# Feed-forward weights cast once into DRAM scratch, then loaded from there by SyncE, in an eight-core attention and gated feed-forward layer

## The chip, the cores and the metric

One Trainium2 chip, all 8 of its cores, each running the same program on its own data. The metric is the device time in microseconds of the slowest core. Cores 0 to 3 work on batch entry 0 and cores 4 to 7 on entry 1; within an entry each core owns every fourth block of 128 query rows, 2048 rows in all. The cores never exchange data.

## What is computed

The reference, cut to what matters (x is 2 x 8192 x 2048, float32):

```python
xn = layernorm(x)
# attention: 16 query heads, 4 key/value heads, head size 128, ternary weights
qkv = xn @ ternary(w_qkv).T
q, k = rope(rms_norm(q)), rope(rms_norm(k))
y = softmax(causal(q k^T / sqrt(128))) v
s = rms_norm(y) @ ternary(w_proj).T
# feed-forward, int8 weights, 2048 -> 8192 -> 2048
gate = silu((xn @ w_gate) * s_gate)
up = (xn @ w_up) * s_up
f = ((gate * up) @ w_down) * s_down
out = x + s * silu(f)
```

## The kernel before

The program is written with explicit instruction streams for each engine, in blocks: inside a `with nc.Block()` each engine has its own list of instructions with semaphore waits, and every engine waits for all others at the end of a block. The order on an engine is the order of the source. DMAs are issued by the queue of the engine in whose stream they stand: SP (SyncE) and POOL (GpSimd) in this version.

**Weight preparation (L159 to L244).** 40 row tiles of w_qkv and w_proj (24 and 16) are loaded and cast by POOL (L175), made ternary by VectorE (L182 to L213, semaphore s_tern), transposed by TensorE (L234) and copied back (L222, L224). The w_qkv part stays in SBUF (wqkvT), the w_proj part goes to the DRAM scratch scr_WpT (L243). POOL may load tile i once tile i-2 is ternary, so the last load is issued while tile 38 is being worked on. ScalarE has nothing to do in this block.

**Phase A1 (L321 to L494), 64 iterations.** Each takes 128 rows of x: SP loads them (L331, two buffers xbuf, free once the normalised copy of two iterations earlier is made), VectorE and ScalarE normalise, TensorE transposes and multiplies with the K and V weights, K is normalised and rotated with tables costab and sintab (L324, L325; the smaller query tables qcostab and qsintab are loaded by L326, L327 and waited for here too, by s_tab). POOL stores V for each iteration (L338, two buffers vstage) and K for every four iterations (L342).

**Phase A2 (L522 to L658), 16 iterations.** The same for the core's own rows, giving queries and the transposed xn, which POOL stores to scr_XnT and scr_Q (L535, L538).

**Phase BC (`_emit_phase_bc`, L809 to L1300).** Four query blocks t of 512 rows, and for each:

- attention over 16 heads (L985 to L1001): scores (L933), softmax pieces on VectorE and ScalarE, transposes of the probabilities (L950), the product with V (L967). The four heads of a key/value group g share one K tile and one V tile in the buffer shC; SP loads them at the start of a group (L825, L826), after the last score product (b_smm) and the last product with V (b_pv, L822) of the group before. K is 512, 1024, 1536 or 2048 KB for t = 0 to 3, V the same. The query load of the group's first head (L836) stands behind them;
- gate and up (L1020 to L1042): 16 output chunks oc. For each, POOL loads 2048 KB of w_gate and 2048 KB of w_up, cast from int8 to bfloat16 on the way (L898, L901), into one of two buffer pairs; from the third chunk on it waits until the chunk two before is multiplied (b_gum);
- down (L1050 to L1075): 16 output chunks hc. TensorE multiplies with the projection chunk (L1056, 16 matmuls), then with the down chunk (L1064, 64 matmuls); ScalarE, VectorE and TensorE combine and transpose the result; VectorE adds x (L1228); SP stores the output (L862). The projection chunk comes by SP (L852, 512 KB of scr_WpT in 256-byte pieces), into one buffer. The down chunk comes by POOL (L911, 2048 KB, cast from int8), into one of two buffers (wdbuf), as soon as the chunk two before is multiplied (b_dmm). x comes by SP (L858).

What sets the order on SP in a down chunk: it waits for b_pmm (projection of the chunk before), issues L852, waits for the chunk before to be read out of its buffer, issues L858, waits for the output of this chunk and issues L862; only then does it come to the next chunk.

## Time and profile before

| | us |
|---|---|
| median of 2 runs | 13908.0 |
| the two runs | 13791.47 and 14024.53 |
| profiled execution, its own time | 13954.24 |
| its span on the slowest core (core 4) | 13952.6 |
| spans of the 8 cores | 13842.5 to 13952.6 |
| TensorE matmul busy on core 4 | 7963.0 |
| VectorE busy on core 4 | 5878.7 |
| ScalarE busy on core 4 | 2258.3 |
| GpSimd busy on core 4 | 461.5 |

The profiled execution's time and its span on core 4 differ by 1.6 us, so nearly nothing lies around the span. All 8 cores do the same amount of work (the causal lengths are rounded to the same chunk counts), which is why their spans agree within 1%. No engine is busy all the time: most of the program is a chain of short instructions that hand over from one engine to the next, and the profile is to be read by stages.

### The profile page before, as it was taken

What the parts mean: (1) busy time and instruction counts of PE and PEld (TensorE: products, weight loads), DVE (VectorE), ACT (ScalarE), POOL (GpSimd) and SP (SyncE); (2) the same over time, 40 slices, a digit from 0 to 9 for tenths busy, and PEclk for the clock granted to TensorE, in tenths of its full rate; (3) what the DMA queues carried; (4) which work ended last, traced back from release to release, by engine and by line L of the source; (5) the groups of instructions that cost most, each with busy time, mean ns of one, the idle gap of its engine ahead of it and who ended that gap; (6) DMA issues with size and microseconds to landing.
All of it is one profiled execution on the core that took longest, in us unless ns stands there. A gap on an engine that the chain in (4) does not pass through costs nothing.

```text
span 13952.6 us, 127831 instructions; the slowest of 8 cores (13842.5 to 13952.6 us)
## 1 busy us (share of the span) xinstructions
PE 7963.0 (57%) x33027; PEld 3445.3 (25%) x33027; DVE 5878.7 (42%) x17260; ACT 2258.3 (16%) x6394; POOL 461.5 (3%) x414
## 2 busy tenths in 40 slices
PE   1144444443488555549755555569655555555975
PEld 1022222221133222224322222234222222222432
DVE  8744444445420045550005556530026566655000
ACT  0011111111110022220002222210012222222000
POOL 0000000000000000000000000000000000000000
PEclk9966666665589765558875555579665555555887
DMA  2311111110058800006880000037850000000588
GB/s 35 72 52 51 52 52 46 43 37 11 16 121 123 87 16 8 15 7 145 108 85 12 11 11 1 17 73 135 80 64 2 14 1 14 1 20 16 133 106 84
DMA packets 1186182, 688.97 MB, mean 49 GB/s; under 512 B 819664, under 2 KB 1159904, under 8 KB 1173728
## 3 DMA queue, kind: packets, MB, share of 16 engines
q0 software_dynamic: 806016, 457.20, 22.3%
q1 hardware_dynamic: 379488, 223.59, 7.2%
q8 instruction: 321, 5.26, 0.2%
q14 instruction: 357, 2.92, 0.1%
HBM read 441.66 MB, written 58.72 MB: 36 GB/s over the span
## 4 chain that ended last, share of the span: by engine, by line
PE 38%; DVE 17%; issue 7%; DMA 6%; ACT 6%; DVEq 2%; SPq 0%; ACTq 0%; POOL 0%; POOLq 0%
PE b_tp L950 7%; PE b_acc L1064 7%; PE b_pss L1028 6%; PE b_pss L1037 6%; PE b_acc L967 5%; ACT b_P L1256 5%; DVE b_ncm L1114 5%; DMA b_S<-scr_WpT 5%; DVE b_PT L1149 4%; DVE b_P L1133 4%; PE b_acc L1056 3%; PE b_pss L933 2%; DMA b_q<-scr_Q 1%; DVE b_pss L1111 1%; DVEq L1137 0%
## 5 line engine op out<-in xcount | busy, mean ns | idle before, releaser
L950 PE MATMUL b_tp<-idb,b_P 128*128 128x128 bf16 x8704 | 1504.7, 264 | 1729.5 <-DVEq L1138 1232.1
L1256 ACT ACTIVATE b_P<-b_pss,b_ncm 128x512 bf16<-128x512 f32 x2176 | 1475.8, 684 | 4398.0 <-DVE b_ncm L1114 4388.6
L1114 DVE TENSOR_REDUCE b_ncm<-b_pss 128x1 f32<-128x512 f32 x2176 | 1445.7, 688 | 982.7 <-PE b_pss L933 956.6
L933 PE MATMUL b_pss<-b_shC,b_q 128*128 128x512 bf16 x2176 | 1191.6, 558 | 1168.4 <-ACT b_P L1256 866.9
L1149 DVE COPY b_PT<-b_tp 128x256 bf16<-128x256 bf16 x4352 | 1223.3, 292 | 967.3 <-PE b_tp L950 909.5
L950 PEld LDWEIGHTS b_tp<-idb,b_P 128*128 128x128 bf16 x8704 | 906.7, 104 | 2411.4 <-issue 2234.6
L1205 DVE SCALAR_TENSOR_TENSOR b_PT<-b_pss,su_col,b_gts 128x512 bf16<-128x512 f32 x256 | 192.3, 751 | 1776.4 <-PE b_pss L1040 1776.4
L1056 PE MATMUL b_acc<-b_shB,b_S 128*128 128x512 bf16 x960 | 352.3, 547 | 721.2 <-DMA b_S<-scr_WpT 721.2
L933 PEld LDWEIGHTS b_pss<-b_shC,b_q 128*128 128x128 bf16 x2176 | 224.6, 103 | 2060.5 <-issue 2043.4
L967 PE MATMUL b_acc<-b_PT,b_shC 128*128 128x512 bf16 x2496 | 680.4, 442 | 8.9 <-DVE b_PT L1149 3.3
L1133 DVE TENSOR_SCALAR b_P<-b_P,b_sct 128x512 bf16<-128x512 bf16 x2176 | 594.6, 348 | 22.1 <-issue 2.7
L463 PE MATMUL a_tp<-idb,a_xn 128*128 128x128 bf16 x1024 | 176.1, 264 | 678.0 <-ACT a_xn L437 663.4
L1028 PE MATMUL b_pss<-b_xnT,b_shB 128*128 128x512 bf16 x1920 | 474.3, 404 | 68.6 <-DMA b_shC<-w_up 68.6
L1217 DVE COPY b_q<-b_acc 128x512 f32<-128x512 f32 x64 | 44.3, 692 | 1055.1 <-PE b_acc L1058 1055.1
L1064 PE MATMUL b_acc<-b_PT,b_S 128*128 128x512 bf16 x2016 | 464.2, 393 | 37.3 <-DVE b_q L1217 37.3
L1064 PE MATMUL b_acc<-b_PT,b_P 128*128 128x512 bf16 x2016 | 459.4, 391 | 37.6 <-DVE b_q L1217 37.6
L1220 DVE TENSOR_TENSOR b_gts<-b_gts,b_q 128x512 f32<-128x512 f32 x64 | 44.3, 692 | 1028.6 <-ACT b_gts L1299 1028.6
L1037 PE MATMUL b_pss<-b_xnT,b_shC 128*128 128x512 bf16 x1920 | 464.3, 397 | 0.0
L1037 PE MATMUL b_pss<-b_xnT,b_S 128*128 128x512 bf16 x1920 | 463.3, 397 | 0.0
L1028 PE MATMUL b_pss<-b_xnT,b_shC 128*128 128x512 bf16 x1920 | 462.9, 396 | 0.0
L1289 ACT ACTIVATE b_gts<-b_pss,sg_col 128x512 f32<-128x512 f32 x256 | 175.9, 687 | 1680.2 <-PE b_pss L1031 1680.2
L1256 ACT ACTIVATION_READ_ACCUMULATOR b_P<-b_pss,b_ncm 128x1 f32 x2176 | 424.3, 195 | 0.0
(185 smaller groups left out, 7355.4 us busy)
## 6 DMA issues: line engine op xcount, KB each, us to landing
a_x<-xb SPq DMA_DIRECT2D x64, 1024.0 KB, 5.5
b_shB<-w_gate POOLq DMA_DIRECT2D x32, 2048.0 KB, 9.7
b_shC<-w_up POOLq DMA_DIRECT2D x32, 2048.0 KB, 14.6
b_shC<-w_gate POOLq DMA_DIRECT2D x32, 2048.0 KB, 9.7
b_S<-w_up POOLq DMA_DIRECT2D x32, 2048.0 KB, 14.6
b_S<-w_down POOLq DMA_DIRECT2D x32, 2048.0 KB, 18.1
b_P<-w_down POOLq DMA_DIRECT2D x32, 2048.0 KB, 18.0
b_S<-scr_WpT SPq DMA_DIRECT2D x64, 512.0 KB, 10.5
```

The source lines that it names most:

```text
L933: t_.matmul(ps_s[idx % 3][:], qsb2[:, 512 * (hidx % 2) + 128 * qs:512 * (hidx % 2) + 128 * (qs + 1)], Ksb[:, 512 * kc:512 * (kc + 1)], sta ...
L950: t_.transpose(tp_slot(idx), Pb[:, 128 * j:128 * (j + 1)], idb[:]).then_inc(b_ptp, 1)
L967: t_.matmul(ps_acc[:], Vtile(ks), PTtile(ks), start=(ks == 0), stop=False)
L1028: t_.matmul(ps_s[0][:], wgbuf[oc % 2][:, 512 * c + 128 * osub:512 * c + 128 * (osub + 1)], xn3(c), start=(c == 0), stop=False)
L1037: t_.matmul(ps_s[1][:], wubuf[oc % 2][:, 512 * c + 128 * osub:512 * c + 128 * (osub + 1)], xn3(c), start=(c == 0), stop=False)
L1056: t_.matmul(ps_acc[:], wpof_b[:, 128 * c:128 * (c + 1)], yrTt(c), start=(c == 0), stop=False)
L1064: t_.matmul(ps_acc[:], wdbuf[hc % 2][:, 128 * osub:128 * (osub + 1)], fuseTt(osub), start=(osub == 0), stop=False)
L1114: v.reduce_max(ncm[:, par + kc:par + kc + 1], ps_s[idx % 3][:], axis=AXX, negate=True).then_inc(b_cm, 1)
L1133: v.tensor_scalar(Pb[:, 512 * kc:512 * (kc + 1)], Pb[:, 512 * kc:512 * (kc + 1)], sct[:, par + kc:par + kc + 1], None, ALU.mult)
L1149: v.tensor_copy(PT3[:, 2 * j2:2 * j2 + 2, 128 * qs:128 * (qs + 1)], tp_pair(idx)).then_inc(b_ptev, 1)
L1205: v.scalar_tensor_tensor(fuseTt(o), ps_s[1][:], su_col[:, o:o + 1], sil[:], ALU.mult, ALU.mult).then_inc(b_fu, 1)
L1256: s.activation(Pb[:, 512 * kc:512 * (kc + 1)], ps_s[idx % 3][:], AF.Exp, bias=ncm[:, par + kc:par + kc + 1], scale=1.0, accum_out=dens[:, ...
```

## The change

Every weight of the feed-forward part is cast to bfloat16 once, in the weight preparation block, and kept in three DRAM scratch tensors of 16 x 128 x 8192 (scr_WG, scr_WU, scr_WD), laid out as the SBUF tiles that are wanted later. POOL loads a tile with the cast and ScalarE's queue stores it, 48 tiles through one SBUF buffer. In phase BC the weights are loaded from these tensors, by SP. To make room in SBUF some buffers of phase A are put on top of others, the query tables are loaded into the key tables at the start of phase A2, and the stores of V and K in phase A1 go to SP. The K load of a group no longer waits for the last product with V of the group before; the V load still does.

```diff
+        rp_stage_t = wqkv_scope.enter_context(nc.sbuf_tensor("p0_rp0", [128, 8192], BF16))
+        rp_stage = [rp_stage_t, rp_stage_t]
...
+            def rp_src(c):
+                if c < 16:
+                    return w_gate[:, 512 * c:512 * (c + 1)].rearrange("(a p) o -> p a o", p=128)
+                if c < 32:
+                    return w_up[:, 512 * (c - 16):512 * (c - 15)].rearrange("(a p) o -> p a o", p=128)
+                return w_down[:, 128 * (c - 32):128 * (c - 31)].rearrange("(n p) h -> p n h", p=128)
...
                         g.dma_start(wbb[i % 2][:], wtile_src(i)).then_inc(s_wld[i % 2], 16)
+                    for c in range(48):
+                        if c >= 1:
+                            g.wait_ge(s_rpst[(c - 1) % 2], 16 * ((c - 1) // 2 + 1))
+                        nfree = 16 if c < 32 else 64
+                        g.dma_start(rp_stage[c % 2][:].rearrange("p (a o) -> p a o", a=nfree),
+                                    rp_src(c)).then_inc(s_rpld[c % 2], 16)
+
+                @blk.scalar
+                def _(s):
+                    for c in range(48):
+                        s.wait_ge(s_rpld[c % 2], 16 * (c // 2 + 1))
+                        s.dma_start(rp_dst(c), rp_stage[c % 2][:]).then_inc(s_rpst[c % 2], 16)
...
-            sq_scr = asb("a_sqscr", [128, 512], F32)
+            sq_scr = rt2[:, 1536:2048]
-            qcostab = asb("a_qcos", [128, 1024], F32)
-            qsintab = asb("a_qsin", [128, 1024], F32)
+            qcostab = costab[:, 0:1024]
+            qsintab = sintab[:, 0:1024]
-            qtst = asb("a_qtst", [128, 2048], BF16)
+            qtst = ktst
...
@@ phase A1, SP; the same stores leave POOL @@
-                    sync.dma_start(qcostab[:], rope_co.rearrange("(a p) d -> p a d", p=128)).then_inc(s_tab, 16)
-                    sync.dma_start(qsintab[:], rope_so.rearrange("(a p) d -> p a d", p=128)).then_inc(s_tab, 16)
                     for i in range(NIT):
...
                         sync.dma_start(xbuf[i % 2][:], xb[128 * i:128 * (i + 1), :]).then_inc(s_ax[i % 2], 16)
+                        if A1LVL >= 3 and i >= 1:
+                            sync.wait_ge(s_vc, i)
+                            sync.dma_start(scr_V[128 * (i - 1):128 * i, :],
+                                           vstage[(i - 1) % 2][:]).then_inc(s_vsp[(i - 1) % 2], 16)
+                        if A1LVL >= 4 and i % 4 == 0 and i > 0:
+                            sync.wait_ge(s_ev, 20 * i)
                             for hd in range(4):
+                                sync.dma_start(scr_K[hd][:, 128 * (i - 4):128 * i],
+                                               ktst[:, 512 * hd:512 * (hd + 1)]).then_inc(s_ksp, 16)
...
@@ phase A2, SP, ahead of the loads of x @@
+                    sync.dma_start(qcostab, rope_co.rearrange("(a p) d -> p a d", p=128)).then_inc(s_tab, 16)
+                    sync.dma_start(qsintab, rope_so.rearrange("(a p) d -> p a d", p=128)).then_inc(s_tab, 16)
...
@@ phase BC, SP, start of a group @@
                             sync.wait_ge(b_smm, head_smm_end[prev_last])
+                        sync.dma_start(Ksb[:, 0:kvt], scr_K[g][:, 0:kvt]).then_inc(b_kv, 16)
+                        if gi > 0:
                             if 2 <= BCLVL < 11:
-                                sync.wait_ge(b_pv, prev_last + 1)
+                                sync.wait_ge(b_pv, 4 * gi)
...
-                        sync.dma_start(Ksb[:, 0:kvt], scr_K[g][:, 0:kvt]).then_inc(b_kv, 16)
                         sync.dma_start(shC[:, 8192:16384].rearrange("p (n d) -> p n d", d=128)[:, 0:kvt // 128, :],
...
@@ phase BC, SP, gate, up and down; the same waits and the loads from w_gate, w_up, w_down leave POOL @@
+                    sync.wait_ge(b_ptp, trYR_end(t))
+                    sync.wait_ge(b_pv, 16 * (t + 1))
...
+                    for oc in range(16):
+                        if oc >= 2:
+                            sync.wait_ge(b_gum, 128 * t + 8 * (oc - 1))
+                        gidx = 16 * t + oc
+                        sync.dma_start(wgbuf[oc % 2], scr_WG[oc]).then_inc(b_wg2[gidx % 2], 16)
+                        sync.dma_start(wubuf[oc % 2], scr_WU[oc]).then_inc(b_wg2[gidx % 2], 16)
+                    sync.wait_ge(b_ptp, trP_end(16 * t + 15))
                     for hc in range(16):
...
                         pidx = 16 * t + hc
+                        if pidx >= 2:
+                            sync.wait_ge(b_dmm, pidx - 1)
+                        sync.dma_start(wdbuf[hc % 2], scr_WD[hc]).then_inc(b_wd2[pidx % 2], 16)
                         sync.wait_ge(b_gum, 128 * (t + 1))
                         if pidx >= 1:
                             sync.wait_ge(b_pmm, pidx)
```

How the order moves, at the three places that matter. First POOL's queue at the end of the weight preparation; p_wb is the tile buffer of the ternary weights, s_tern counts finished tiles, p_rp is the new buffer. Before:

```order
L175 DMA p_wb<-w_qkv 128x2048 [waits s_tern] x22
L175 DMA p_wb<-w_proj 128x2048 [waits s_tern] x16
L169 UNCONDITIONAL_BRANCH
L333 UNCONDITIONAL_BRANCH [waits barrier_Pool_Activation_PE_DVE_SP_gather]
L338 DMA scr_V<-a_vst 128x512 [waits s_vc] x4
```

and now:

```order
L196 DMA p_wb<-w_proj 128x2048 [waits s_tern] x16
L201 DMA p_rp<-w_gate 128x16x512
L201 DMA p_rp<-w_gate 128x16x512 [waits s_rpst0]
L201 DMA p_rp<-w_gate 128x16x512 [waits s_rpst1]
...
L201 DMA p_rp<-w_down 128x64x128 [waits s_rpst0]
L190 UNCONDITIONAL_BRANCH
```

48 loads stand between the last ternary tile and the branch that ends the block, and each but the first waits for a store of ScalarE's queue. That queue, which held nothing here, now has 48 stores (L208), each waiting for a load:

```order
L204 UNCONDITIONAL_BRANCH [waits barrier_Pool_Activation_PE_DVE_SP_release]
L208 DMA scr_WG<-p_rp 128x8192 [waits s_rpld0]
L208 DMA scr_WG<-p_rp 128x8192 [waits s_rpld1]
...
L208 DMA scr_WD<-p_rp 128x8192 [waits s_rpld1]
L190 UNCONDITIONAL_BRANCH
```

Second, SP's queue in the down part of a query block. b_S and b_P hold the two down buffers, b_S also the projection chunk. Before:

```order
L862 DMA out_own<-b_ost 128x4x128 [waits b_ptev]
L852 DMA b_S<-scr_WpT 128x16x128 [waits b_gum,b_pmm]
L858 DMA b_xr<-x_own 128x4x128 [waits b_ptev]
```

and now:

```order
L925 DMA out_own<-b_ost 128x4x128 [waits b_ptev]
L911 DMA b_S<-scr_WD 128x8192 [waits b_dmm]
L915 DMA b_S<-scr_WpT 128x16x128 [waits b_gum,b_pmm]
L921 DMA b_xr<-x_own 128x4x128 [waits b_ptev]
L925 DMA out_own<-b_ost 128x4x128 [waits b_ptev]
L911 DMA b_P<-scr_WD 128x8192 [waits b_dmm]
```

The down load of a chunk stands behind the output store of the chunk before and ahead of its own projection load, in one queue; on POOL it stood alone and ran a chunk ahead.

Third, SP's queue at the start of a key/value group (b_shC holds K and V). Before:

```order
L825 DMA b_shC<-scr_K 128x2048 [waits b_smm,b_pv]
L826 DMA b_shC<-scr_V 128x16x128
```

and now:

```order
L867 DMA b_shC<-scr_K 128x4096 [waits b_smm]
L873 DMA b_shC<-scr_V 128x32x128 [waits b_pv]
```

The wait for b_pv has moved from the K load to the V load (the pieces shown are of two query blocks, hence the sizes).

## Rows read from the trace of the kernel before

**Rows 1.** Cores view: spans and granted clock of all cores.

```profile
core 0: 13850.8 us, clock 0.687
...
core 4: 13952.6 us, clock 0.682
```

**Rows 2.** Windows: us, each engine's busy (instructions), granted clock, DMA share, GB/s.

```profile
core 4: us, PE busy (x) PEld busy (x) DVE busy (x) ACT busy (x) POOL busy (x), PEclk, DMA share, GB/s
0.00:655.00 655.00, 109.21 (x643) 67.03 (x643) 559.96 (x2364) 0.00 (x0) 22.58 (x50) 1.00 0.28 46
655.00:2341.00 1686.00, 794.75 (x3328) 357.21 (x3328) 791.43 (x2432) 272.38 (x833) 68.87 (x128) 0.68 0.16 53
3931.00:4376.00 445.00, 444.16 (x2048) 200.84 (x2048) 47.33 (x63) 45.26 (x65) 37.50 (x30) 0.99 0.77 151
4376.00:4941.00 565.00, 327.08 (x1345) 139.59 (x1344) 35.09 (x65) 10.99 (x16) 41.19 (x17) 0.79 0.81 82
```

**Rows 3.** Waits of TensorE: waiter, released by, us in total, times, longest.

```profile
PE b_acc L1056 <- DMA b_S<-scr_WpT: 721.2, 64, 13.5
PE b_pss L933 <- DMA b_q<-scr_Q: 220.5, 16, 19.9
PE b_pss L1028 <- DMA b_shC<-w_up: 68.6, 4, 17.3
```

**Rows 4.** Timeline of POOL and SP: end of the weight preparation, start of A1.

```profile
615.58 0.53 POOL L175 DMA_DIRECT2D p_wb<-w_proj  x1 [15.56 <-DVE p_wt L213]
...
602.56 47.85 SPq L243 DMA_DIRECT2D scr_WpT<-p_wpst  x4
654.62 0.80 SPq L324 DMA_DIRECT2D a_cos<-rope_c  x1
```

**Rows 5.** DMA issues: form, count, KB each, median us from issue to landing.

```profile
a_x<-xb SPq DMA_DIRECT2D x64, 1024.0 KB, 5.5
b_shB<-w_gate POOLq DMA_DIRECT2D x32, 2048.0 KB, 9.7
b_shC<-w_up POOLq DMA_DIRECT2D x32, 2048.0 KB, 14.6
b_S<-w_down POOLq DMA_DIRECT2D x32, 2048.0 KB, 18.1
scr_V<-a_vst POOLq DMA_DIRECT2D x64, 128.0 KB, 2.0
scr_XnT<-a_xnT POOLq DMA_DIRECT2D x16, 512.0 KB, 4.8
```

**Rows 6.** DMA issues between 4340 and 4376 us.

```profile
b_P<-w_down POOLq DMA_DIRECT2D x1, 2048.0 KB, 14.3
```

**Rows 7.** DMA issues between 12200 and 12260 us, a group start with t = 3.

```profile
b_shC<-scr_K SPq DMA_DIRECT2D x1, 2048.0 KB, 8.1
b_shC<-scr_V SPq DMA_DIRECT2D x1, 2048.0 KB, 17.3
```

**Rows 8.** Timeline of SP at the first group: start, us, line.

```profile
3161.46 0.33 SPq L825 DMA_DIRECT2D b_shC<-scr_K  x1
3161.84 0.43 SPq L826 DMA_DIRECT2D b_shC<-scr_V  x1
```

**Rows 9.** Timeline of down chunk 1 of the first query block, with idle before.

```profile
4403.31 2.75 POOL L911 DMA_DIRECT2D b_S<-w_down  x1 [53.38 <-PE b_acc L1066]
...
4405.89 0.38 SPq L862 DMA_DIRECT2D out_own<-b_ost  x1
4406.42 0.41 SPq L852 DMA_DIRECT2D b_S<-scr_WpT  x1
...
4417.62 5.03 PE L1056 MATMUL b_acc<-b_shB,b_S 128*128 128x512 bf16 x15 [12.42 <-DMA b_S<-scr_WpT]
...
4424.06 13.76 PE L1064 MATMUL b_acc<-b_PT,b_P 128*128 128x512 bf16 x63 [1.19 <-DVE b_q L1217]
```

**Rows 10.** Timeline of down chunk 15, the block's last.

```profile
4911.74 0.40 SPq L852 DMA_DIRECT2D b_S<-scr_WpT  x1
...
4916.62 4.71 PE L1056 MATMUL b_acc<-b_shB,b_S 128*128 128x512 bf16 x15 [6.10 <-DMA b_S<-scr_WpT]
```

**Rows 11.** The projection load (L852), all 64, in us.

```profile
DMA to landing us min/median/max: 4.3/10.5/11.6
```

More of the change, by code:

```diff
@@ L57, in build_program @@
     scr_WpT = nc.dram_tensor("scr_WpT", [16, 128, D], BF16, kind=sk).ap()
+    scr_WG = nc.dram_tensor("scr_WG", [16, 128, 8192], BF16, kind="Internal").ap()
+    scr_WU = nc.dram_tensor("scr_WU", [16, 128, 8192], BF16, kind="Internal").ap()
+    scr_WD = nc.dram_tensor("scr_WD", [16, 128, 8192], BF16, kind="Internal").ap()
     root = ExitStack()
@@ L153, in build_program, with rp_dst @@
                    for i in range(4)]
+            s_rpld = [sem("s_rpld0"), sem("s_rpld1")]
+            s_rpst = [sem("s_rpst0"), sem("s_rpst1")]
+            def rp_src(c):
[4 more added lines that the diff above has]
+                return w_down[:, 128 * (c - 32):128 * (c - 31)].rearrange("(n p) h -> p n h", p=128)
+            def rp_dst(c):
+                if c < 16:
+                    return scr_WG[c]
+                if c < 32:
+                    return scr_WU[c - 16]
+                return scr_WD[c - 32]
             s_wld = [sem("s_wld0"), sem("s_wld1")]
@@ L331, in _ @@
                         sync.dma_start(xbuf[i % 2][:], xb[128 * i:128 * (i + 1), :]).then_inc(s_ax[i % 2], 16)
-                @blk.gpsimd
-                def _(g):
-                    for i in range(NIT):
-                        if A1LVL >= 3:
-                            g.wait_ge(s_vc, i + 1)
-                            g.dma_start(scr_V[128 * i:128 * (i + 1), :], vstage[i % 2][:]).then_inc(s_vsp[i % 2], 16)
-                        if A1LVL >= 4 and i % 4 == 3:
-                            g.wait_ge(s_ev, 20 * (i + 1))
-                            for hd in range(4):
-                                g.dma_start(scr_K[hd][:, 128 * (i - 3):128 * (i + 1)],
-                                            ktst[:, 512 * hd:512 * (hd + 1)]).then_inc(s_ksp, 16)
+                        if A1LVL >= 3 and i >= 1:
[4 more added lines that the diff above has]
+                            sync.wait_ge(s_ev, 20 * i)
+                            for hd in range(4):
+                                sync.dma_start(scr_K[hd][:, 128 * (i - 4):128 * i],
+                                               ktst[:, 512 * hd:512 * (hd + 1)]).then_inc(s_ksp, 16)
+                    if A1LVL >= 3:
+                        sync.wait_ge(s_vc, NIT)
+                        sync.dma_start(scr_V[128 * (NIT - 1):128 * NIT, :],
+                                       vstage[(NIT - 1) % 2][:]).then_inc(s_vsp[(NIT - 1) % 2], 16)
+                    if A1LVL >= 4:
+                        sync.wait_ge(s_ev, 20 * NIT)
+                        for hd in range(4):
+                            sync.dma_start(scr_K[hd][:, 128 * (NIT - 4):128 * NIT],
+                                           ktst[:, 512 * hd:512 * (hd + 1)]).then_inc(s_ksp, 16)
                 @blk.vector
@@ L348, in _ @@
                         if i == 0:
-                            v.wait_ge(s_tab, 64)
+                            v.wait_ge(s_tab, 32)
                         v.wait_ge(s_ax[i % 2], 16 * (i // 2 + 1))
@@ L542, in _ @@
                     for m in range(NM2):
+                        if m == 0:
+                            v.wait_ge(s_tab, 64)
                         v.wait_ge(s_ax2[m % 2], 16 * (m // 2 + 1))
@@ L665, in _ @@
                     sync.wait_ge(s_p0sp, 16 * NPT)
+                    sync.wait_ge(s_rpst[0], 16 * 24)
+                    sync.wait_ge(s_rpst[1], 16 * 24)
         wqkv_scope.close()
@@ L682, in _emit_phase_bc @@
     scr_XnT, scr_WpT = env["scr_XnT"], env["scr_WpT"]
+    scr_WG, scr_WU, scr_WD = env["scr_WG"], env["scr_WU"], env["scr_WD"]
     w_gate, w_up, w_down = env["w_gate"], env["w_up"], env["w_down"]
```

48 lines of the change are left out of this document (13 added, 35 removed).

## The prediction

> **What bounds the kernel now.** I first read the spans of the cores [rows 1]: all within 1%, so core 4 stands for all. Then the stretches [rows 2], because the change touches four stages with different limits. In the weight preparation (0 to 655 us) VectorE is busy 560 of 655 us, ScalarE has no instruction at all, and the block ends with its slowest engine. Phase A1 (655 to 2341) takes 1686 / 64 = 26.3 us an iteration, with no engine busy even half of it. In the gate and up part (3931 to 4376) TensorE is busy 444.2 of 445 us at clock 0.99, which is its level of 2.4 GHz: the weight loads are entirely hidden there. The down part (4376 to 4941) is 565 us for 16 chunks, 35.3 each, with TensorE busy 327.
>
> Third, what TensorE waits for among DMAs [rows 3]. There are three such waits: for the projection chunk, 721.2 us in 64 times; for the query load behind K and V, 220.5 in 16; for the first gate and up pair of each query block, 68.6 in 4. The reader is to see what is missing: no wait for w_down or for a later gate chunk. The casts on the way cost TensorE at most these 68.6 us directly. So the loads that the change replaces give little; the question is what the 48 conversions cost where they are put.
>
> **1. The conversions, the large term.** Before, POOL issues its last tile at 615.58, VectorE finishes, the last scr_WpT store goes out at about 650, and A1's first load is issued at 654.62 [rows 4]. Now POOL goes on at 616.1 with 48 load and store pairs. There is one buffer, so load c+1 waits until store c has landed, and store c waits for load c: nothing overlaps. The block's end waits for POOL and ScalarE, and all of A1 stands behind it.
>
> - A gate or up tile. The load of w_gate is the same transfer as today and lands in 9.7 us [rows 5]; w_up's 14.6 is queued behind it, which gives 14.6 + 1.1 - 9.7 = 6.0 us as the rate of one without its fixed part, so 9.7 is the price of one alone.
> - A down tile. Its median is 18.1 beside other traffic [rows 5]; the one issued in the gate part, with nothing beside it, took 14.3 [rows 6]. I take 14.3.
> - The store: 2048 KB from 128 rows of 16 KB, a shape no store has before. The nearest row is the mirror transfer, the K load of t = 3, 8.1 us [rows 7]. A 512 KB store in 256-byte pieces took 4.8 [rows 5], against 4.3 for the load of that shape at its shortest [rows 11], so I add 0.5: 8.6. Bounds: 4.8 (no quicker than a quarter of the bytes) and 4 x 4.8 = 19.2 (all at that store's pace).
> - Two handovers by semaphore, 0.2 each (an estimate; TensorE, waiting for the projection chunk, and SP, behind VectorE, react within that).
>
> A cycle is 9.7 + 8.6 + 0.4 = 18.7 us for 32 tiles, 598, and 14.3 + 8.6 + 0.4 = 23.3 for 16, 373; together 971. The last store isn't waited for: 962. The chain ends at 616 + 962 = 1578, and A1's first load comes there instead of at 654.6: **+923 us**. Only the first 38 us lie beside VectorE's work. With the store's bounds, (4.8 - 8.6) x 47 = -179 and (19.2 - 8.6) x 47 = +498.
>
> The Trainium skill (page "DMA: Bandwidth & Descriptors", section "Anatomy of one DMA — SWDGE (gpsimd) path") prices a DMA at 2.0 us plus its bytes at 436 GB/s. For 2 MB that is 6.8 us, where the K row has 8.1: measurement and page differ, and the row is used. By the page's figure for the store the term would be an estimated 85 us smaller.
>
> **2. The down part.** Today the POOL load of a later down chunk goes out 3 us ahead of the projection load (4403.31 and 4406.42) [rows 9], and the two share the DMA engines: the projection load takes 10.5 in the median but 4.3 at its shortest [rows 11]. At hc = 15, where no down load is beside it, TensorE starts 4.9 us after the issue [rows 10], not 11.2 as in chunk 1 [rows 9]. Now the down load stands just ahead of it in the same queue. K and V show what that does: K lands after 8.1, V, issued 0.4 later [rows 8] in 256-byte pieces, after 17.3, so V adds 9.6 for 2048 KB [rows 7], and a quarter of it, 2.4, for 512 KB. The projection chunk lands 8.1 + 2.4 = 10.5 after the down load's issue, and the output store ahead of both adds about 1: 11.5, where 11.2 passes today between the issue and the start of TensorE [rows 9]. That is +0.3, say 0.4 with the second issue, for 14 chunks of a block (chunk 0 has its down load early in both). Chunk 15 pays 11.5 - 4.9 = 6.6. Sum: 4 x (14 x 0.4 + 6.6) = **+49 us**. Bounds: below, the down load costs the projection nothing and it lands in 4.3, 56 x (4.3 - 10.5) = -347; above, the down load is as slow as today's 18.1 and the projection lands 2.4 behind it, 60 x 10 = +600. The down chunk itself, landed ahead of the projection, is never waited for. Queued behind SP's waits are only the projection and x loads of the same chunk; x is needed some 30 us later.
>
> The Trainium skill (same page, section "Queues, rings and completion order") has each DMA engine go round between queues but take one queue's work in ring order. That speaks against the move: a small load is no longer served beside the large one but behind it. The row for today's pair (10.5) and the sum for the new order (about 11) come out almost alike, so it would change the part by under 1 us a chunk.
>
> **3. Gate and up.** Only the first pair of each query block is seen. Now 8.1 + 5.7 (a further 2 MB, by the K row less about 2.4 of start-up) = 13.8, against 14.6 + 1.1 = 15.7 today: -2 x 4 = **-9 us**, bounds 0 and -68.6. The other 60 pairs need 14 us in chunks of 445 / 16 = 27.8 us: hidden. What covers them is the TensorE time of a chunk; they would show only if a pair took twice as long.
>
> **4. K ahead of V.** The K load now runs under the last product with V. TensorE's wait (13.8 in the mean) loses K's share: about 5.4 at 2048 KB (8.1 less start-up, plus its issue), 4.1, 2.9 and 1.6 at the smaller ones, for the three group changes inside each block: 3 x 14.0 = **-42 us**. At a block's start both loads are issued together as before. Bounds: 0, and 12 x 8.1 = -97.
>
> **5. Phase A.** V and K stores on SP stand between loads of x. The load for iteration i+1 is now issued when iteration i-1 ends, a whole 26 us before its use; it lands in 5.5, a V store in 2.0 [rows 5]. Cost 0; without that cover it would be at most 64 x 5.5 = 352 us. The query tables leave the start of A1 and appear at the start of A2, about 5 us each way: 0. The shared scratch buffers add no wait.
>
> **Sum.** 923 + 49 - 9 - 42 = +921 on the profiled 13954.2: 14875. That execution was 46 us above the median of the runs shown, which differ by 233 among themselves; I lean a little towards the median and predict **14860 us**, 6.8% over 13908.
>
> **Rivals.**
> - *Slow stores.* If the store runs at the pace of the 256-byte stores, 19.2, term 1 grows by 498: about 15360. For it: no large store exists in the trace, and all eight cores now write at once. Against: the load of the same shape has 16 KB rows and is over twice as fast per byte as V's in small pieces. 9%.
> - *The down load blocks the projection.* Its place is L915 behind L911; price up to 10 us in each of 60 chunks: about 15430. For it: the down load has lost its head start of a whole chunk. Against: K lands in 8.1, not 18.1. 6%.
> - *Not slower.* The one mechanism: the conversion cycle is set by rates alone. Load 6.0 (the up row less the gate row) plus the lower store bound 4.8 gives 10.8 x 48 = 518, less the 38 covered: +480; and the down load, out of POOL's queue, leaves the projection load at 4.3: -347. With -42 and -9 that is +82, 14036, the same within 2%. It decides from a cycle of about (278 + 398 + 38) / 48 = 14.9 us with the full gain in the down part. Against: 9.7 for the gate load alone is a row, not a guess. 2%.
> - *The conversions don't delay A1.* They would if the block didn't wait for POOL; but A1's first row stands behind the last store today. Then about 13950. 1%.
>
> **How the numbers follow.** The forecast has 82%. Its own spread is the store (8 to 11 us for most outcomes), the down part (-1 to +3 us a chunk) and the 233 us between the two runs. The range 14650 to 15200 holds nearly all of it and leaves the slow cases above outside. A measurement here tells about 2% from no change. Slower by over 2%: 0.96; within 2%: 0.03; faster: 0.01.
>
> **What would show it.** In the changed kernel's windows TensorE should be idle for some 920 us after 655, with POOL issuing a load every 18.7 and then 23.3 us; a store row of 8 to 9 us; the wait on the projection chunk 721 plus about 49; the query wait near 180; and the gate part at 445 a block as now. I am wrong if the store lands in over 12 us, if the cycle isn't load plus store, or if the wait on the projection chunk doubles or disappears.

## The result, and the profile after

The changed kernel takes 14741.86 us (median of 11 runs, 14648.75 to 15012.74), the kernel before 14007.4 (10 runs, 13790.73 to 14230.14). Compared over the executions in which neither half of the chip ran at a lowered clock, the ratio is 1.0648, with a 95% interval of 1.0585 to 1.071, slower by 6.5%, while the two medians over all runs give 1.052. The forecast was 14860, 14650 to 15200, slower.

First the stages, because the total mixes terms of both signs. The table is worked out from the issue times of a few DMAs in the two profiled executions (the first table load of A1, the first x_own load, the first K load, gate load, projection load and last output of each query block), as the mean over cores 0, 2, 4 and 6, in us:

| stage | before | after | difference | forecast |
|---|---|---|---|---|
| start to A1's first load | 655 | 1506 | +851 | +923 |
| A1 | 1686 | 1681 | -5 | -5 |
| A2 | 820 | 827 | +7 | +5 |
| attention, four blocks | 6541 | 6486 | -55 | -42 |
| gate and up, four blocks | 1937 | 1868 | -69 | -9 |
| down, four blocks | 2257 | 2238 | -19 | +49 |

The sum, +710 us, is 5.1% of this pair of executions, which lie 720 us apart (13952.6 and 14672.7 on their slowest cores). The profiled execution of the kernel before is 164 us above its quickest run (13790.73), which is one reason why this pair shows less than 6.5%. The difference in gate and up is almost all clock, not work: of the 16 blocks on these four cores eight took over 470 us before and three after, and the median block is 466.3 before and 460.9 after. In the long ones the granted clock is 0.81 to 0.96 over the block, in the others 0.98; I call the others quiet. More on that at the end.

The windows of core 0, after (the columns are those of [rows 2]):

```profile
0.00:655.00 655.00, 109.16 (x643) 67.18 (x643) 560.43 (x2364) 0.00 (x0) 24.82 (x52) 1.00 0.30 58
655.00:1506.00 851.00, 0.00 (x0) 0.00 (x0) 0.00 (x0) 0.00 (x0) 78.17 (x46) 1.00 1.20 224
1512.00:3192.00 1680.00, 770.78 (x3264) 357.25 (x3328) 791.53 (x2432) 272.37 (x833) 0.00 (x0) 0.68 0.16 54
```

The first row is the weight preparation as it was in [rows 2], with the same 2364 VectorE instructions. The second row is new: 851 us in which TensorE, VectorE and ScalarE execute nothing. The third is A1, in the same time as before.

The timeline of POOL on core 0 at the start of that gap, and in its down tiles:

```profile
617.13 1.17 POOL L201 DMA_DIRECT2D p_rp<-w_gate  x1
639.23 1.15 POOL L201 DMA_DIRECT2D p_rp<-w_gate  x1 [20.94 <-DMA scr_WG<-p_rp]
656.72 1.14 POOL L201 DMA_DIRECT2D p_rp<-w_gate  x1 [16.34 <-DMA scr_WG<-p_rp]
673.57 1.14 POOL L201 DMA_DIRECT2D p_rp<-w_gate  x1 [15.71 <-DMA scr_WG<-p_rp]
...
1253.36 2.74 POOL L201 DMA_DIRECT2D p_rp<-w_down  x1 [18.72 <-DMA scr_WD<-p_rp]
1274.81 2.75 POOL L201 DMA_DIRECT2D p_rp<-w_down  x1 [18.70 <-DMA scr_WD<-p_rp]
```

Each load waits for the store before it. The cycle is 17.2 us for gate and up tiles, 21.2 to 23.0 for down tiles (22.0 in the mean); forecast were 18.7 and 23.3.

The DMA issues after (form, count, KB each, median us to landing), to be read against [rows 5 to 7] and [rows 11]:

```profile
p_rp<-w_gate POOLq DMA_DIRECT2D x16, 2048.0 KB, 10.0
scr_WG<-p_rp ACTq DMA_DIRECT2D x16, 2048.0 KB, 6.3
p_rp<-w_down POOLq DMA_DIRECT2D x16, 2048.0 KB, 14.3
scr_WD<-p_rp ACTq DMA_DIRECT2D x16, 2048.0 KB, 6.8
b_shB<-scr_WG SPq DMA_DIRECT2D x32, 2048.0 KB, 7.8
b_S<-scr_WD SPq DMA_DIRECT2D x32, 2048.0 KB, 8.0
b_S<-scr_WpT SPq DMA_DIRECT2D x64, 512.0 KB, 9.7
b_shC<-scr_K SPq DMA_DIRECT2D x4, 2048.0 KB, 8.0
b_shC<-scr_V SPq DMA_DIRECT2D x4, 2048.0 KB, 11.7
```

And what TensorE waits for among DMAs, which answers to [rows 3]:

```profile
PE b_acc L1092 <- DMA b_S<-scr_WpT: 737.1, 64, 13.7
PE b_pss L969 <- DMA b_q<-scr_Q: 170.9, 16, 20.2
PE b_pss L1064 <- DMA b_shC<-scr_WU: 60.5, 4, 16.2
```

These are the waits of core 0, those of [rows 3] are core 4's. As the mean over cores 0, 2, 4 and 6, the wait on the projection chunk went from 724.4 to 734.1 us, 10 longer; the query wait is 49 shorter and the first gate and up pairs 8 shorter. Of the weights that the change moved only the first gate and up pair of a block is in either list: TensorE waits for none of the others, before or after. So the change pays 851 us for loads that TensorE had waited for directly for at most 69. What the down load costs indirectly, by slowing the projection load, the list doesn't name; e4 and e6 show it.

### The profile page after: what moved, and what is told of

It reads as the page before. It is cut to its first block, busy times and chain, and to the rows that moved or that the text cites. A ratio compares the mean times of both kernels' runs of the same rounds, so it can differ in the third digit from the quotient of the medians.

```text
span 14672.7 us, 127436 instructions; the slowest of 8 cores (14563.9 to 14672.7 us)
## 1 busy us (share of the span) xinstructions
PE 7725.8 (53%) x32438; PEld 3428.8 (23%) x33027; DVE 5878.0 (40%) x17260; ACT 2257.1 (15%) x6394; POOL 150.9 (1%) x142
## 4 chain that ended last, share of the span: by engine, by line
PE 35%; DVE 17%; issue 8%; DMA 5%; ACT 5%; DVEq 2%; SPq 0%; another core or an unknown queue 0%; ACTq 0%
PE b_tp L986 7%; PE b_acc L1100 6%; PE b_pss L1073 6%; PE b_pss L1064 6%; DVE b_ncm L1150 5%; PE b_acc L1003 5%; DMA b_S<-scr_WpT 4%; ACT b_P L1292 4%; DVE b_PT L1185 4%; DVE b_P L1169 4%; PE b_acc L1092 2%; PE b_pss L969 2%; DVE b_pss L1147 1%; DMA b_q<-scr_Q 1%; DVEq L1173 0%
## 5 line engine op out<-in xcount | busy, mean ns | idle before, releaser
L969 PE MATMUL b_pss<-b_shC,b_q 128*128 128x512 bf16 x2031 | 1111.4, 557 | 1195.4 <-ACT b_P L1292 955.8
L1092 PE MATMUL b_acc<-b_shB,b_S 128*128 128x512 bf16 x936 | 339.5, 539 | 738.0 <-DMA b_S<-scr_WpT 737.1
L1169 DVE TENSOR_SCALAR b_P<-b_P,b_sct 128x512 bf16<-128x512 bf16 x2176 | 594.8, 348 | 21.2 <-issue 1.5
L392 DVE TENSOR_REDUCE a_xsum<-a_x 128x1 f32<-128x2048 f32 x64 | 145.7, 2276 | 890.5 <-DMA a_x<-xb 890.5
L1064 PE MATMUL b_pss<-b_xnT,b_shB 128*128 128x512 bf16 x1876 | 459.0, 397 | 62.7 <-DMA b_shC<-scr_WU 60.5
L501 PEld LDWEIGHTS a_tp<-idb,a_xn 128*128 128x128 bf16 x1024 | 106.6, 104 | 1596.6 <-issue 1569.1
## 6 DMA issues: line engine op xcount, KB each, us to landing
b_shC<-scr_WU SPq DMA_DIRECT2D x32, 2048.0 KB, 12.4
b_S<-scr_WU SPq DMA_DIRECT2D x32, 2048.0 KB, 12.6
```

The source lines that it names most:

```text
L501: t.transpose(tp[(n - 1) % 4][:, 0:128], xn[:, 128 * g:128 * (g + 1)], idb[:]).then_inc(s_tp, 1)
L969: t_.matmul(ps_s[idx % 3][:], qsb2[:, 512 * (hidx % 2) + 128 * qs:512 * (hidx % 2) + 128 * (qs + 1)], Ksb[:, 512 * kc:512 * (kc + 1)], sta ...
L1064: t_.matmul(ps_s[0][:], wgbuf[oc % 2][:, 512 * c + 128 * osub:512 * c + 128 * (osub + 1)], xn3(c), start=(c == 0), stop=False)
L1092: t_.matmul(ps_acc[:], wpof_b[:, 128 * c:128 * (c + 1)], yrTt(c), start=(c == 0), stop=False)
L1169: v.tensor_scalar(Pb[:, 512 * kc:512 * (kc + 1)], Pb[:, 512 * kc:512 * (kc + 1)], sct[:, par + kc:par + kc + 1], None, ALU.mult)
```

## The experiments

My theory was that the loss is the serial conversion chain and nothing else, and that the gains and small losses of phase BC are matters of place in SP's queue. Eight kernels; the stages given below are again means over cores 0, 2, 4 and 6 of the profiled execution. Beside e1 to e4 the kernel before took 14241.55 us (7 runs, 14067.38 to 14321.11), beside e5 to e8, on another chip, 13968.46 (13 runs, 13784.27 to 14269.55).

**e1: the conversions alone, added to the kernel before.**

```diff
+            rp_stage_t = p0sb("p0_rp0", [128, 8192], BF16)
+            rp_stage = [rp_stage_t, rp_stage_t]
...
+                    for c in range(48):
+                        if c >= 1:
+                            g.wait_ge(s_rpst[(c - 1) % 2], 16 * ((c - 1) // 2 + 1))
+                        g.dma_start(rp_stage[c % 2][:]..., rp_src(c)).then_inc(s_rpld[c % 2], 16)
+                @blk.scalar
+                def _(s):
+                    for c in range(48):
+                        s.wait_ge(s_rpld[c % 2], 16 * (c // 2 + 1))
+                        s.dma_start(rp_dst(c), rp_stage[c % 2][:]).then_inc(s_rpst[c % 2], 16)
...
                 sync.wait_ge(s_p0sp, 16 * 16)
+                sync.wait_ge(s_rpst[0], 16 * 24)
+                sync.wait_ge(s_rpst[1], 16 * 24)
```

> The kernel before with the 48 conversions alone (one buffer, same chain), its result unused; phase BC still loads from w_gate, w_up and w_down by POOL. Theory (the loss is the serial chain at the block's end, and nothing else in the change costs): A1's first load moves from 655 to about 1505 us (+850), plus about 6 for the last store, which this kernel waits for; the time is +855, 6.2% over before, and every later stage is as before. Rival 1 (part of the loss comes from the weight loads on SP in the down part): this kernel is slower by clearly less than the change is. Rival 2 (chain hidden behind A1): under +100.

A1's first load came at 1513 us (+858), A1 took 1683, attention 6545, gate and up 1940, down 2293: the later stages as before, within the scatter of the clock. The waits in phase BC are those of [rows 3]:

```profile
PE b_acc L1092 <- DMA b_S<-scr_WpT: 723.9, 64, 13.4
PE b_pss L969 <- DMA b_q<-scr_Q: 219.9, 16, 21.0
```

The median was 14919.82 us (5 runs, 14884.87 to 15036.45), 678 above the kernel before beside it, where 855 were expected; both scatter by 150 to 250 us, so the stage, +858, is the evidence and not the total. By it the chain alone costs as much as, and a little more than, the whole change does; rivals 1 and 2 fall. This is the direct proof of the large term.

**e2: K ahead of V, alone, in the kernel before.**

```diff
                             sync.wait_ge(b_smm, head_smm_end[prev_last])
+                        sync.dma_start(Ksb[:, 0:kvt], scr_K[g][:, 0:kvt]).then_inc(b_kv, 16)
+                        if gi > 0:
+                            sync.wait_ge(b_pv, prev_last + 1)
-                            if 2 <= BCLVL < 11:
-                                sync.wait_ge(b_pv, prev_last + 1)
-                        sync.dma_start(Ksb[:, 0:kvt], scr_K[g][:, 0:kvt]).then_inc(b_kv, 16)
```

> The kernel before with the K load of a group issued ahead of the wait for the last product with V, and nothing else. Theory: TensorE's wait for the query load falls from 220.5 us to about 170 as in the changed kernel, attention shortens by about 50 us on every core (6541 to 6490), the whole by 0.3%, which the timed rounds can hardly tell from nothing. Rival (the shorter attention of the changed kernel came from V and K stores or from less DMA traffic): attention stays at about 6541.

Attention took 6492 us (the four cores 6483 to 6498), 49 less than before, and the wait is the changed kernel's:

```profile
PE b_pss L931 <- DMA b_q<-scr_Q: 171.4, 16, 21.0
```

The theory holds: 49 of the 55 us that attention gained come from this one move. The median of the four timed runs was 14093.5, that of the kernel before beside them 14241.55 (7 runs); those differ by more than the move can give, so the stage is the evidence and not the total.

**e3: two staging buffers in the changed kernel.**

```diff
-        rp_stage_t = wqkv_scope.enter_context(nc.sbuf_tensor("p0_rp0", [128, 8192], BF16))
-        rp_stage = [rp_stage_t, rp_stage_t]
+            rp_stage = [p0sb(f"p0_rp{i}", [128, 8192], BF16) for i in range(2)]
...
-                        if c >= 1:
-                            g.wait_ge(s_rpst[(c - 1) % 2], 16 * ((c - 1) // 2 + 1))
+                        if c >= 2:
+                            g.wait_ge(s_rpst[c % 2], 16 * (c // 2))
```

> The changed kernel with two staging buffers, so that load c+1 runs beside store c. Theory (cycle was load plus store only because of the one buffer; the DMA engines carry both): cycle falls from 17.0 to about 11 for gate and up tiles and from 21.8 to about 16 for down tiles, the chain from 890 to 32 x 11 + 16 x 16 = 610, A1 starts near 1235 and the time falls by about 270 us against the changed kernel. Rival (reads and writes are carried side by side, the load alone is the limit): cycle 9.7 and 14.3, or even 6 and 11.5 with loads back to back, A1 starts at 1000 to 1150. Rival (engines are saturated by one stream already and the two slow each other fully): cycle stays near 16.

A1's first load came at 1295 us, 211 earlier than in the changed kernel, where 270 were expected. POOL on core 4, in the down tiles (start, us, engine, line, idle before):

```profile
1079.30 2.75 POOL L200 DMA_DIRECT2D p_rp<-w_down  x1 [14.00 <-issue]
1096.02 2.74 POOL L200 DMA_DIRECT2D p_rp<-w_down  x1 [13.97 <-issue]
1112.75 2.75 POOL L200 DMA_DIRECT2D p_rp<-w_down  x1 [14.00 <-issue]
```

These come every 16.7 us, no store named any longer before them, and on the slowest core the load lands in 16.6: in the down tiles the load alone sets the pace, as the first rival has it, but more slowly than its 14.3. The first 32 tiles take 13.0 us each (615.93 to 1031.40), where 11 were expected. There POOL still waits for stores (371 us in 30 times on core 4), and on the slowest core the gate load now lands in 12.6 us in the median instead of 10.0 and its store in 12.7 instead of 6.3, each beside the other. So the one buffer was what made the cycle a sum, and part of the overlap is lost again because load and store slow each other. In these tiles neither rival fits: the cycle is far over 9.7, let alone 6, and under 16. The median of two runs was 14664.21 us.

**e4: down loads behind the projection load, a chunk ahead, in the changed kernel.**

```diff
-                        if pidx >= 2:
-                            sync.wait_ge(b_dmm, pidx - 1)
-                        sync.dma_start(wdbuf[hc % 2], scr_WD[hc]).then_inc(b_wd2[pidx % 2], 16)
+                        if hc == 0:
...
                         sync.dma_start(wpof_b.rearrange("h (c o) -> h c o", c=16), ...
+                        if hc < 15:
+                            if pidx >= 1:
+                                sync.wait_ge(b_dmm, pidx)
+                            sync.dma_start(wdbuf[(hc + 1) % 2],
+                                           scr_WD[hc + 1]).then_inc(b_wd2[(pidx + 1) % 2], 16)
```

> The changed kernel with each down load moved behind the projection load of the chunk before it on SP, a chunk ahead of its use. Theory (in the down part TensorE waits for the projection chunk because 2 MB of down weights stand ahead of it in the queue): the projection load lands in about 4.5 us as in chunk 15 before, TensorE's wait falls from 737 to about 350, the four down parts from 2238 to about 1860 in all (the matmuls behind a shorter idle are less often at the lower clock). Rival (the projection load in 256-byte pieces is slow by itself): the wait stays above 650.

```profile
PE b_acc L1098 <- DMA b_S<-scr_WpT: 393.9, 64, 6.9
...
b_S<-scr_WpT SPq DMA_DIRECT2D x64, 512.0 KB, 4.6
```

The first row is TensorE's wait, the second the projection load's landing: 4.6 us where the changed kernel has 9.7. The wait fell by 343 us on core 0 (344 in the mean of the four), the down parts by 271 to 1967, where 1860 were expected. What the wait gave, a lower clock took back in part. Eight blocks took 474 to 478 us at a granted clock of 0.85, against a median of 559 at 0.80 in the changed kernel: 83 each, or 332 for four. The other eight, on all four cores, took 492 to 528 at 0.73 to 0.81. So the expected 378 wasn't reached even where the clock held. The rival (the projection load is slow by itself) falls. The median of four runs was 14603.69 us.

**e5: two buffers, and the conversions spread over the weight preparation.**

```diff
+                    cnext = 0
                     for i in range(NT0):
                         if i >= 2:
                             g.wait_ge(s_tern, i - 1)
                         g.dma_start(wbb[i % 2][:], wtile_src(i)).then_inc(s_wld[i % 2], 16)
+                        ncv = (2 if i % 4 == 3 and i < 36 else 1) if i >= 1 else 0
+                        for c in range(cnext, min(48, cnext + ncv)):
+                            if c >= 2:
+                                g.wait_ge(s_rpst[c % 2], 16 * (c // 2))
+                            g.dma_start(rp_stage[c % 2][:]..., rp_src(c)).then_inc(s_rpld[c % 2], 16)
+                        cnext = min(48, cnext + ncv)
```

> The changed kernel with two staging buffers and its 48 conversions spread over the weight preparation: one conversion load behind each ternary tile load on POOL, two behind every fourth. Theory (the loss is a matter of place: VectorE is the bound of this block and the conversions can lie beside it): with about 13 to 16 us a conversion against 16 us a tile the chain nearly fits, A1 starts at 660 to 750, the time falls to about 50 us under before (K ahead) up to +40. Rival 1 (the ternary tile loads, behind the conversions' waits on POOL, come late and VectorE stalls): A1 starts at 800 to 1000. Rival 2 (POOL's descriptor writing slows VectorE, or is slowed by it): VectorE's busy time of the block rises from 560 us.

A1's first load came at 822 us, not at the expected 660 to 750: of the 851 us 684 are gone, 167 are left. The time is 14033.08 (11 runs), the ratio to the kernel before 1.0057 with an interval of 1.0004 to 1.011: the same within 2%, about 80 us over it where -50 to +40 were expected. The waits of VectorE on core 2 up to 820 us, and its busy time there:

```profile
DVE p_gsum L218 <- DMA p_wb<-w_proj: 93.4, 13, 22.4
DVE p_gsum L218 <- DMA p_wb<-w_qkv: 46.3, 6, 13.4
...
0.00:380.00 380.00, 55.16 (x323) 33.71 (x323) 287.50 (x1185) 0.00 (x0) 41.25 (x55) 1.00 1.11 292
380.00:655.00 275.00, 34.96 (x208) 21.67 (x208) 188.10 (x767) 0.00 (x0) 39.25 (x30) 1.00 1.85 281
655.00:820.00 165.00, 18.88 (x112) 11.66 (x112) 98.33 (x413) 0.00 (x0) 24.55 (x14) 1.00 2.22 261
```

VectorE waits 140 us for the ternary tiles, where it was 7 before. They are issued about a tile, 16 us, ahead of their use [rows 4]; they landed in 5.6 and 6.0 us before and land in 14.7 (w_qkv) and 18.9 (w_proj) now. It waits another 13 us for a slower scr_WpT store, and its busy time is 573.9 us against 560. Together (133 + 13 + 14) that is 160 of the 165 us by which A1 starts later on this core. So it is rival 1 that accounts for what is left (it gave 800 to 1000), and rival 2 has at most 14 us. Whether the tiles are late because they stand behind conversions on POOL or because the DMA engines are full (they move 261 to 292 GB/s all through) these runs don't separate.

**e6: the down loads back on POOL, from the scratch tensor.**

```diff
+                    g_.wait_ge(b_ptp, trP_end(16 * t + 15))
+                    g_.wait_ge(b_gum, 128 * t + 8 * 14)
+                    for hc in range(16):
+                        pidx = 16 * t + hc
+                        if pidx >= 2:
+                            g_.wait_ge(b_dmm, pidx - 1)
+                        g_.dma_start(wdbuf[hc % 2], scr_WD[hc]).then_inc(b_wd2[pidx % 2], 16)
...
-                        sync.dma_start(wdbuf[hc % 2], scr_WD[hc]).then_inc(b_wd2[pidx % 2], 16)
```

> The changed kernel with the down loads from the scratch tensor put back on POOL's queue, at the place and with the waits that they had before. Theory (what the projection load loses is the engines' time for 2 MB, whoever issues it, so the queue makes little difference): the projection load lands in 7 to 9.7 us, because the down load starts 3 us ahead of it and takes 8 instead of 14 to 18; TensorE's wait is 560 to 740, the down parts 2120 to 2240. Rival (the queue's order alone makes the wait): the projection load lands in 5 or less and the wait is near 400 as in e4.

```profile
PE b_acc L1095 <- DMA b_S<-scr_WpT: 587.2, 64, 10.3
...
b_S<-scr_WpT SPq DMA_DIRECT2D x64, 512.0 KB, 8.2
```

587 us and a landing in 8.2 are in the range of the theory (560 to 740, 7 to 9.7) and far from the rival's 400; the down parts took 2120. The down load now lands in 8.5 us instead of 18.1 and has a head start of 3, so it slows the projection load less, but from another queue too it does slow it (8.2 us against 4.6 in e4): the order in one queue is not all. The scratch tensor is here worth 2257 - 2120 = 137 us to the down part, of which the median block gives 4 x 31 = 124; apart from the 8 us of the first gate and up pairs it is the only place where it is worth anything, and the change gave it away by putting the load into SP's order (2238). The scratch copy differs from w_down in two things, no cast and 16 KB rows instead of 128-byte pieces, and no run separates them. The median of two runs was 14713.84 us, dominated by the conversion chain that e6 keeps.

**e7: the kernel before with K ahead and the projection load a chunk ahead.**

```diff
+                        if hc < 15:
+                            sync.wait_ge(b_pmm, pidx + 1)
+                            sync.dma_start(wpof_b.rearrange("h (c o) -> h c o", c=16),
+                                           scr_WpT[:, :, 128 * (hc + 1):128 * (hc + 2)]
+                                           .rearrange("c h o -> h c o")).then_inc(b_wp, 16)
                         sync.wait_ge(b_ptev, trZ_end(t, hc) // 2)
                         sync.dma_start(out_own[...
```

The load that stood at the head of the chunk is kept for hc = 0 alone; K ahead is the edit of e2.

> The kernel before with two moves on SP: K ahead (as e2), and the projection load of the next chunk issued as soon as this chunk's projection is multiplied, ahead of the wait for the chunk's output. No scratch for the feed-forward weights. Theory (the only DMA wait worth anything in phase BC is the projection load's, and it is one of place): the wait of 721 us falls to under 50, the projection matmuls run at the higher clock, a down chunk falls from 35 to about 24 us, the down parts from 2257 to about 1560, the time by 700 + 50 = 750 us under before, 5%. Rival (something else is right behind: the POOL down load, 14 to 18 us, becomes the wait as the chunk shortens): the down parts stay over 1800. Rival 2 (granted clock falls as TensorE idles less): the down parts end between 1700 and 1900.

```profile
PE b_pss L1032 <- DMA b_shC<-w_up: 72.3, 4, 18.8
PE b_acc L1060 <- DMA b_S<-scr_WpT: 19.7, 4, 5.0
...
b_S<-w_down POOLq DMA_DIRECT2D x32, 2048.0 KB, 19.0
b_S<-scr_WpT SPq DMA_DIRECT2D x64, 512.0 KB, 11.3
```

13205.95 us (4 runs, 13191.78 to 13286.41), a ratio of 0.9498 with an interval of 0.9392 to 0.9603: about 5% faster than the kernel before, and by the two ratios 11% faster than the changed one. The interval is wide, but all four runs lie over 490 us below the quickest of the 13 beside them (13784.27). The projection load still takes 11.3 us beside a cast down load of 19.0, and nobody waits for it but in the first chunk of each block. The down parts took 1515 us (1560 were expected), a quiet block 362 instead of about 556. The wait of 721 was one of place. The down parts gained 742, more than the wait: in a quiet block TensorE's busy time is 304 to 307 us at a granted clock of 0.95 or 0.96, where it was 320 to 330 at 0.80. Neither rival shows: the POOL load isn't waited for, and the down parts ended under both of their bounds.

**e8: the changed kernel with spread conversions, early projection load, and down loads a chunk ahead.** The edits are those of e5, e7 and e4 together.

> The changed kernel with everything put right: conversions spread as in e5, projection load a chunk ahead as in e7, down loads from scratch a chunk ahead on SP. Theory (once nothing waits for weights, int8 with a cast or bfloat16 from scratch makes no difference): phase BC as e7 within 1%, so the time is that of e7 plus what e5 shows of delay in the weight preparation. Rival (DMA traffic of the casts slows or throttles phase BC): phase BC is over 2% shorter than in e7.

13234.11 us (4 runs), ratio 0.9523 (0.9371 to 0.9676). Its phase BC on the four cores is 6484 + 1859 + 1481 = 9824 us against 6497 + 1934 + 1515 = 9946 in e7, 1.2% less: over the 1% of the theory and short of the 2% of the rival. Quiet blocks are alike (458 against 461 for gate and up, 362 and 362 for down), so most of the 1.2% is how many blocks ran at a lowered clock, and whether the casts have a part in that, one execution of each can't say. Against it stand 818 - 654 = 164 us more at the start. In time e7 and e8 are 28 us apart, within the scatter of either: casting once, even well placed, buys nothing measurable here.

## Why the prediction was right, and where its terms were off

**What bounds the kernel.** Right: TensorE's list of DMA waits held the whole possible gain (721, 220 and 69 us), and the weights of the feed-forward part were hardly in it. Two things it didn't draw from the list: that the 721 could be had by one move on SP, which e7 shows, and that a load for which nobody waits can still lengthen the wait for another, which e4 and e6 show.

**The sum.** The stages give +710 us where 921 were forecast. Of the 211 missing, 72 are in the conversions, 68 in the down part, 60 in gate and up and 13 in attention, less 2 in phase A. That the median, 14741.86, still lies only 118 us from the forecast of 14860 is partly luck: the forecast stood on 13908, the median of two runs, and ten runs gave 14007.4. The medians rose by 734 us where 952 were forecast.

**Term 1, the conversions, +923.** Measured +851, and +858 alone in e1, which includes the wait for the last store. Nothing overlapped and A1 stood behind it, as argued. The load prices were good: 9.7 forecast, 10.0 measured; 14.3 and 14.3. The term that was mis-sized is the store: 8.6 us taken from the mirror load plus 0.5, 6.3 and 6.8 measured. With 47 stores waited for, (8.6 - 6.4) x 47 is about 100 us; longer handovers and a little slower loads gave some of it back (cycle 17.2 where 10.0 + 6.3 + 0.4 makes 16.7). The Trainium skill's formula (page "DMA: Bandwidth & Descriptors", section "Anatomy of one DMA — SWDGE (gpsimd) path", 2.0 us plus the bytes at 436 GB/s) gives an estimated 6.8 for a DMA issued by GpSimd. For these stores, which ScalarE's queue issues, it is nearer than the mirror row (6.3 and 6.8 measured); for the loads of the same shape on SP, 7.8 to 8.0 in the changed kernel, the row is nearer. For this shape a store lands sooner than a load.

**Term 2, the down part, +49.** Measured -19 in all, which splits in two. The waits of TensorE (L1056 before, L1092 after) in the first block of core 4, chunk by chunk, are 4.9 us in chunk 0, 12.0 to 13.5 in chunks 1 to 14 (mean 12.5) and 6.1 in chunk 15 before; 4.5, 11.7 to 12.5 (mean 12.1) and 12.4 after. So chunk 15 pays 6.3 us, as forecast (6.6), and the other fourteen gain 0.4 us each where they should have lost 0.4. The rows of chunk 1 and the last wait of chunk 15, after:

```profile
5241.60 0.50 SPq L911 DMA_DIRECT2D b_P<-scr_WD  x1
5242.26 0.36 SPq L915 DMA_DIRECT2D b_S<-scr_WpT  x1
...
5252.65 6.12 PE L1092 MATMUL b_acc<-b_shB,b_S 128*128 128x512 bf16 x15 [12.16 <-DMA b_S<-scr_WpT]
...
5751.33 5.95 PE L1092 MATMUL b_acc<-b_shB,b_S 128*128 128x512 bf16 x15 [12.45 <-DMA b_S<-scr_WpT]
```

From the issue of the down load to TensorE's start 11.05 us pass where 11.5 were forecast. The step that was mis-sized is small: most likely the 1 us for the output store, which stood ahead of the projection load before the change too [rows 9], but no run isolates it. Per block the waits give 6.3 - 14 x 0.4, nearly nothing, and the median blocks agree (559.4 and 559.1). The -19 comes from the blocks with a lowered clock (573 to 597 us at 0.71 to 0.77 in four before, one of 567 after). e4 and e6 show the mechanism behind the term at its true price: with the 2 MB out of the way the projection load lands in 4.6 us. The prediction put the difference between a small load beside the large one and one behind it at under 1 us a chunk; in e6 TensorE's wait, as the mean over four cores, is (734 - 590) / 60 = 2.4 us shorter in each, the head start of 3 us included.

**Term 3, gate and up, -9.** TensorE's wait for the first pairs fell from 68.6 to 60.5: right. (The -2 x 4 of the sum is -8.) The other 61 us of that stage are clock, which the prediction had no term for.

**Term 4, K ahead, -42.** -55 in the change, -49 alone (e2): right, a little low. The other 6 are not explained.

**Term 5, phase A, 0.** -5 and +7 for the tables' move, and A1 unchanged with all its stores on SP: right.

**The rivals.** Slow stores: refuted, they are quicker than taken. The argument against it had a misreading: V's 17.3 us of [rows 7] are counted behind K, V itself adds 9.6, and mostly issued apart from K it lands in 11.7 after the change, so small pieces cost 1.2 to 1.5 times the K load and not over twice. The blocked projection: the wait rose by 10 us in 64 chunks, not by 600. Not slower: it asked for a cycle under 14.9 us together with 347 us from the down part; the cycle was 17.2 and 22, and the down part gave 19. With two buffers, e3, the cycle was 13.0 and 16.7, 14.2 in the mean, and A1 still started 640 us later than before. Conversions hidden behind A1: refuted by the empty 851 us.

## What to carry to other kernels

Before work is moved out of a loop, look at who waits for it there: a transfer that nobody waits for costs no wait of its own however often it is repeated, while the same transfer in front of a block's barrier costs its full latency. It can still slow another transfer that is waited for, so look at what is in flight beside each load in the list. A chain through one buffer costs load plus store; a second buffer made it less than their sum, but here not as little as the load alone had taken (13.0 and 16.7 us against 10.0 and 14.3). And where the list of waits names a load with its issue right behind the previous step's last instruction, move the issue to the moment when its buffer comes free; here that move, with K ahead, was worth 5% (742 us in the down parts, 44 in attention) and the change's whole apparatus nothing measurable.

## What the runs showed of the hardware

- A 2048 KB store from 128 rows of 16 KB lands in 6.3 to 6.8 us, the same shape loaded in 7.8 to 8.0 (changed kernel). Beside each other a cast load of 10.0 and a store of 6.3 become 12.6 and 12.7 (e3).
- The projection load, 512 KB in 256-byte pieces, lands in 4.6 us with no 2 MB load ahead of it (e4), in 8.2 beside one that started 3 us earlier in another queue (e6), in 9.7 behind one in its own queue (changed kernel) and in 10.5 beside a cast one from 128-byte pieces (before).
- TensorE's granted clock fell in the middle of uninterrupted work in some blocks and not in others of the same execution. In the second gate and up part of core 4 before (windows, same columns):

```profile
6343.00:6393.00 50.00, 50.00 (x221) 22.06 (x220) 5.26 (x7) 4.81 (x7) 4.57 (x4) 0.95 0.72 163
6393.00:6443.00 50.00, 50.00 (x210) 21.60 (x209) 5.26 (x7) 4.12 (x6) 3.57 (x4) 0.90 0.39 90
6443.00:6493.00 50.00, 50.00 (x208) 21.45 (x206) 4.51 (x6) 4.81 (x7) 3.29 (x3) 0.88 0.74 168
```

  TensorE is busy throughout, the clock goes from 0.95 to 0.88, below its level of 2.4 GHz and well above 1.2, and from there on a matmul of L1028 takes 435 ns in the median where it takes 379 in the first block. The part took 505 us instead of 461; others took up to 556. The lowered clock is shared by pairs of neighbouring cores. In the first gate and up part before (3935 to 4376 us) these are the rows of cores 4, 5, 6 and 7:

```profile
3935.00:4376.00 441.00, 441.00 (x2041) 199.67 (x2039) 47.33 (x63) 45.26 (x65) 37.50 (x30) 1.00 0.77 149
3935.00:4376.00 441.00, 436.34 (x2022) 197.59 (x2020) 48.08 (x64) 43.29 (x63) 37.50 (x30) 1.00 0.77 147
3935.00:4376.00 441.00, 438.08 (x1654) 183.00 (x1686) 39.04 (x52) 37.70 (x54) 29.66 (x26) 0.82 0.54 123
3935.00:4376.00 441.00, 441.00 (x1689) 183.05 (x1687) 39.72 (x53) 36.42 (x53) 29.68 (x26) 0.82 0.55 124
```

  All four are busy with matmuls all through, two at full clock and two at 0.82. In six of the kernels (before, after, e1, e4, e7, e8), 96 gate and up blocks of a pair, the two cores of each pair (0 and 1, 2 and 3, 4 and 5, 6 and 7) agree within 0.03, while the pairs differ and the lowest value is 0.80. So what lowers it is not something that one core does alone. In the four kernels that cast in phase BC (before, e1, e2, e7) 25 of 64 blocks, one core of each pair counted, took over 470 us, in the six that load bfloat16 22 of 96. That would suit a rule by which the casts draw the clock down, but the counts of single executions run from 4 to 8 and from 1 to 7, on different chips, and no run here isolates it: it stays open. Executions of one kernel differ with it: among those of the kernel before beside e5 to e8, a core takes 13757 us at a mean clock of 0.693 and another 14268 at 0.665.
